# A scan's opening reordered: normalisation ahead of the later squarings, memsets behind the norm

### What is the reference?

```python
x = x + _L0_attn_ref(_layernorm(x, axis=-1), ...)   # the scan
x = x + _L0_xattn_ref(_layernorm(x, axis=-1), ctx_1024, ctx_1024, ...)
...
# inside the scan, B, S, D = 4, 256, 128:
xB = jnp.einsum('bsd,dn->bsn', x, Bm)
def step(h, u_t):
    h = h @ A + u_t
    return (h, h)
h_final, states = lax.scan(step, h0, jnp.swapaxes(xB, 0, 1))
context = jnp.einsum('bsn,dn->bsd', states, W_ctx)
```

### Which lines change?

The norm's tiles on ScalarE follow the copy of the third power instead of the fifth, and the copy of the fourth power follows the normalisation. TensorE squares four times, transposes both halves, multiplies by Bm, and squares the fifth, sixth and seventh time behind the product with Bm, in level 0 and in level 1. ScalarE copies those powers behind its state copies of the same levels. GpSimd waits for VectorE's four normalised tiles before it clears the buffers of the next sublayer.

```diff
-NORM_AFTER = 5
+NORM_AFTER = 4
...
         def _(pool):
+            pool.wait_ge(s.z_vector, NT // 2)
             narrow_prepare(pool, n, cross)
...
-            power_copies(range(1, NORM_AFTER + 1))
+            power_copies(range(1, NORM_AFTER))
             norm_z_scalar(act, k, s, 0)
-            power_copies([NORM_AFTER + 1])
             norm_z_scalar(act, k, s, 1)
-            power_copies(range(NORM_AFTER + 2, LEVELS))
+            power_copies([NORM_AFTER])
             norm_zT_scalar(act, k, s)
             for level in range(LEVELS + 1):
                 act.wait_ge(level_done[1], level + 1)
                 act.activation(hs[:, half(1)], k.ps[:, 3, :], ACT.Copy).then_inc(copied[1], 1)
+                if NORM_AFTER + 1 + level < LEVELS:
+                    power_copies([NORM_AFTER + 1 + level])
...
             norm_tensor(pe, k, s, 0)
-            square(NORM_AFTER + 1)
             norm_tensor(pe, k, s, 1)
-            for level in range(NORM_AFTER + 2, LEVELS):
-                square(level)
             pe.wait_ge(k.weights_loaded, 16)
             for i in range(2):
                 wait_zT(pe, s, i)
                 pe.matmul(k.ps[:, 2 + i, :], W["Bm"], k.zT[:, half(i)], start=True, stop=True,
                           skip_group_check=True).then_inc(level_done[i], 1)
+            square(NORM_AFTER + 1)
...
                     project_ctx("wv0", VALUE_BANKS[level - 1], level - 1)
+                if NORM_AFTER + 2 + level < LEVELS:
+                    square(NORM_AFTER + 2 + level)
```

### What does the profiler show before the change?

The page is one execution under the profiler, slowest core; times in us unless marked ns, Lnnn a source line. Parts: engine busy times, 40 slices in busy tenths (PEclk is TensorE's granted clock), DMA queues, the critical chain, the costliest instruction groups (busy, mean ns, idle before and its releaser), DMA issues. The chain is left out here.

```text
span 660.4 us, 11815 instructions
## 1 busy us (share of the span) xinstructions
PE 562.5 (85%) x4796; PEld 377.8 (57%) x4796; DVE 388.8 (59%) x863; ACT 276.3 (42%) x390; POOL 16.6 (3%) x20
## 2 busy tenths in 40 slices
PE   5964778895999999975778988799999999999784
PEld 3752444443577776662434546486678568667563
DVE  4466768865182594267777845736635653663544
ACT  2442645672465889405546763051133015013112
POOL 5000000000000000040000000000000000000000
PEclk9988878997899999978759998989999999999897
DMA  5000000002900004336000000002200500220001
GB/s 200 1 0 0 2 1 1 1 2 62 327 1 1 1 0 170 128 126 160 1 1 1 2 2 0 1 1 45 51 1 1 94 1 2 52 43 1 2 1 32
DMA packets 24552, 25.17 MB, mean 38 GB/s; under 512 B 2548, under 2 KB 20884, under 8 KB 24212
## 3 DMA queue, kind: packets, MB, share of 16 engines
q1 hardware_dynamic: 24212, 23.43, 12.6%
q10 hardware_dynamic: 288, 1.00, 0.4%
HBM read 19.00 MB, written 5.41 MB: 37 GB/s over the span
## 5 line engine op out<-in xcount | busy, mean ns | idle before, releaser
L1390 PEld LDWEIGHTS ps<-w,hidden 128*128 128x128 f32 x512 | 65.9, 192 | 28.8 <-issue 24.4
L1379 PE MATMUL ps<-zT,w 128*128 128x512 f32 x128 | 67.5, 618 | 1.3 <-DMA w<-in_w 1.3
L1390 PE MATMUL ps<-w,hidden 128*128 128x128 f32 x512 | 66.5, 275 | 1.4 <-ACT hidden L1352 1.4
L1871 DVE SCALAR_TENSOR_TENSOR box_e<-ps,box_e 128x512 f32<-128x512 f32 x64 | 41.0, 684 | 45.1 <-PE ps L1747 45.0
L1818 ACT ACTIVATE box_e<-ps 128x1024 f32<-128x1024 f32 x32 | 32.8, 1024 | 67.0 <-PE ps L1731 66.6
L1352 ACT ACTIVATE hidden<-ps 128x512 f32<-128x512 f32 x64 | 36.4, 597 | 34.7 <-PE ps L1379 34.6
L1805 ACT ACTIVATE box_factors<-ps 128x512 f32<-128x512 f32 x16 | 9.6, 597 | 96.9 <-PE ps L1766 96.9
L974 ACT ACTIVATE cross_e<-ps 128x1024 f32<-128x1024 f32 x32 | 32.6, 1024 | 30.8 <-PE ps L904 30.7
L974 ACT ACTIVATE rotary_e<-ps 128x1024 f32<-128x1024 f32 x32 | 32.8, 1024 | 26.6 <-PE ps L904 26.1
L1856 DVE TENSOR_REDUCE box_top<-ps 128x4 f32<-128x1024 f32 x32 | 38.4, 1214 | 9.1 <-PE ps L1715 8.7
L1320 DVE SCALAR_TENSOR_TENSOR x<-ps,comb,x 128x128 f32<-128x128 f32 x64 | 17.8, 343 | 43.8 <-PE ps L1390 43.7
(11 more groups left out here) (259 smaller groups left out, 955.1 us busy)
## 6 DMA issues: line engine op xcount, KB each, us to landing
pair_features<-box_feat SPq DMA_DIRECT2D x4, 1024.0 KB, 6.0
box_pairs<-pair_features SPq DMA_DIRECT2D x64, 64.0 KB
w<-in_w SPq DMA_DIRECT2D x8, 256.0 KB, 5.6
box_rows<-in_box_rows SPq DMA_DIRECT2D x1, 2048.0 KB, 8.7
wide<-in_wide SPq DMA_DIRECT2D x4, 512.0 KB, 6.1
w<-in_w SPq DMA_DIRECT2D x1, 1536.0 KB, 9.4
box_pairs<-size_waves SPq DMA_DIRECT2D x16, 80.0 KB
weights<-in_weights ACTq DMA_DIRECT2D x1, 844.0 KB, 7.8
```

What stands on the lines that cost most here:

```text
L1379: pe.matmul(k.ps[:, 4 + i % 4, :], w1[:, e, tile(c)], k.zT[:, half(part)], start=True, stop=True).then_inc(hidden_ready, 1)
L1390: mm = pe.matmul(k.ps[:, 2 * (e % 2) + t // 4, tile(t % 4)], h[:, e % 2, c, tile(t)], w2[:, e, c, :], start=(c == 0), stop=(c == FC - 1))
L1871: ins_ = dve.scalar_tensor_tensor(out=part, in0=k.ps[:, G_BANK + 2 * (n % 2) + r, :] .rearrange("p (h q) -> p h q", h=H), scalar=1e-6, in1 ...
```

### How long did it take before?

| what | value |
|---|---|
| time, median of 3 runs | 662.97 us (662.84 to 663.34) |
| profiled execution, its own time | 662.15 us |
| its span | 660.4 us |
| TensorE matmul, busy | 562.5 us, 85% |
| TensorE weight load, busy | 377.8 us, 57% |
| VectorE, busy | 388.8 us, 59% |
| ScalarE, busy | 276.3 us, 42% |
| GpSimd, busy | 16.6 us, 3% |
| mean granted TensorE clock | 0.926 |

### Faster or slower?

The kernel now needs 0.64% less time.

The changed kernel takes 658.91 us (median of 20 runs, 654.87 to 661.42), the kernel before 663.15 us in the same measurement (20 runs, 660.41 to 665.37). The ratio is 0.9936, with a 95% interval of 0.9919 to 0.9952: 3.2 to 5.4 us less.

What follows compares the result with a forecast made beforehand. One chain sets the time: squares, transposes, input projection, levels. Level 0 gains 2.1 to 3.4 us, squares six and seven cost 1.0, net 1.1 to 2.4, taken as 2.0: 661.0 us, range 659.3 to 663.0.

Steps and rivals of the forecast that it cites:

- The start of the product with Bm: On TensorE: squares one to four, then eight transposes, first projection at about 13.8 us instead of 18.55.
- The norm freed of GpSimd's memsets: Start of the norm: with the memsets put behind, it ends about 1.1 us sooner, near 10.2 instead of 11.3.
- the price of the way from the product to level 0: TensorE before level 0: projections two times 1.7 us, square five 0.4 to 0.9, key projection 0.9 to 1.8.
- the denser stream should bring the fast rate earlier: TensorE's rate, roughly doubled near 20.3 us before, should rise earlier; the reason for taking 2.0 us net.
- Squares six and seven in the levels: Inside levels already full on TensorE: four passes of 0.13 each, about 0.5 us per square, 1.0 together.
- The memsets under the copies from PSUM: Memsets run under the zT and scan_h copies, some 8 us from about 11.2; nothing lost there.
- The feared way to the other side: Fast rate no earlier, later phases meet low clock at a worse place: about 664.5 us; slower by over 0.2%: 0.11.

### Why the prediction came out too small

The main cause of the gain: in the new order TensorE reaches the product with Bm 9.30 us after its first matmul instead of 14.18, since squares five to seven, each behind a copy on ScalarE, no longer stand ahead of it and ScalarE's tiles no longer wait for the fifth power. Of those 4.88 us, 0.30 go on the way from the product to level 0 (a square more there, shorter passes against it) and 0.89 on the squares in levels 0 and 1: 3.69 us are left at the output product. The timed difference of 4.2 us (3.2 to 5.4) covers that; what it has beyond 3.69 was not located. The prediction was a gain of 2.0 us, to 661.0 us in a range from 659.3; it had the direction and the mechanism, and one term too dear.

- The start of the product with Bm was right: forecast 13.8 us (squares one to four, then the eight transposes without a wait), measured 14.09 in an execution whose first weights landed 0.42 us later, and 13.65 in a second trace.
- The norm freed of GpSimd's memsets, which the forecast put 1.1 us sooner, was right in size (its first step took 0.17 us instead of 1.31) but carried nothing: with the memsets alone put back the product started 9.25 us after the first matmul, against 9.30, and the kernel took 0.9931 of the time before (0.9904 to 0.9959). TensorE's four squares end later than the first tiles in both.
- **The step that failed is the price of the way from the product to level 0.** It was put at 4.7 to 6.1 us (two halves of 1.7 each, square five 0.4 to 0.9, the key projection 0.9 to 1.8; the prediction's own upper end is 0.1 lower), as if the passes, the single matmul records, stayed long until near the moment of the kernel before. It measured 3.66: 2.32 for the product instead of 3.4, 0.44 for the square, 0.90 for the projection. So the term was 1.0 to 2.4 us too dear, and the product's two halves alone 1.1. The passes became short inside the product: the first entry of the granted clock, at full speed, begins at 15.16 us instead of 20.04. The prediction named this ("the denser stream should bring the fast rate earlier") and still priced the long passes.
- How much of the gain hangs on that rate: with the same kind of added products filling TensorE's waits in both orders, the new order led by 2.88 us (output product 29.52 us after the first matmul against 32.40). So the order is worth about 2.9 us and the earlier short passes the other 0.8, an estimate by subtraction, since the clock's first entry begins 8.80 us after the first matmul in the old order so filled and 7.79 us after it in the new one, and since each kernel was traced once.
- Squares six and seven in the levels, a cost that the forecast put at 0.5 us each, were right: measured 0.89 for both, with TensorE busy throughout (8.70 of 8.70 us in levels 0 to 2).
- The memsets under the copies from PSUM cost nothing, as forecast: the zT copy took 0.69 us beside them. The Trainium skill, "SBUF — State Buffer", section "Who interferes with whom", says that VectorE in a two-port mode and GpSimd exclude each other for a whole instruction, and that VectorE with at most one SBUF input and outside those modes does not contend. The traces fit both: the small TENSOR_SCALAR took 1.31 us and ended as the memset did, and the copy, whose input lies in PSUM, took 0.69. In which mode an instruction ran, no row here shows.
- The feared way to the other side, a worse place of the low clock in later stages, did show in single executions: in the two traced ones of the changed kernel the cross attention took 95.09 and 95.05 us at a granted clock of 0.86, against 93.08 at 0.89 in the one of the kernel before. Over 20 runs it did not take the gain.

In the traces neither half of the reordering does the work alone. Moving only squares six and seven gave 0.71 us at the output product: the product started 2.47 us earlier, but the tiles still waited for the fifth power and the product's passes were long nearly to its end (3.49 us). Bringing only the tiles and transposes forward gave 2.16 us. In the timed runs that second half alone (0.9943 of the time before, 0.9920 to 0.9966) cannot be told from the whole change (0.9936, 0.9919 to 0.9952), so that the squares behind the product add to it rests on the traces.

### What carries over to other kernels?

When serial steps, each waiting for another engine's copy, stand ahead of a stage that has no need of them yet, move them to where TensorE is dense: a square that held up the chain for 1.69 us ahead of the product cost about 0.44 us in the levels. Before pricing moved matmuls, look at how long the same pass takes early and late in the trace; if it differs by two, say from which moment the short price holds, and give the sum for both. A change of order can move that moment: here it came 5 us sooner and saved about 1 us more than forecast. Relieving an engine of a wait (VectorE, 1.1 us) gave nothing here, where another engine was the one that arrived last.

### What did the runs show of the hardware?

- The PEclk column read 1.00 from 4 to 38 us of the kernel before, yet the same 512-column pass took 1,061 ns early and 592 ns late. Up to 20.04 us that 1.00 is not a reading: the trace has no entry of the granted clock ahead of it, and the column counts such time as full. In all eight traces the first entry, at 1.00, the 2.4 GHz level, begins where the passes become short (between 12.23 and 20.04 us). Ahead of it a square of two products held TensorE for 0.85 us (17.70 to 18.55 in the kernel before), behind it for 0.44 (16.41 to 16.85 in the changed one): a ratio of about two, so the early passes fit the 1.2 GHz level.
- Where TensorE idled less beforehand, the passes became short earlier: at 20.04 us in the kernel before and at 13.22 with its waits filled, at 15.16 and 14.66 in the changed kernel and at 12.23 with its waits filled. TensorE's own stream alone did not fix the moment: with the memsets early and the same stream to 0.1 us it came 11.65 us after the first matmul, against 10.36 and 10.29.
- The changed kernel with its waits filled had the lowest ratio of the study, 0.9912 (0.9877 to 0.9946), but its interval overlaps with that of the changed kernel, 0.9936 (0.9919 to 0.9952): that the filling adds there is shown in the trace (0.79 us at the output product) and not in the times.
- The Trainium skill, "TensorE: Matmul & The Clock Gate", section "What's actually happening", has the clock follow how busy the array has been, and calls the number of slow matmuls "run-variable". The first agrees with the filled kernels (13.22 against 20.04 us). On the second, two traces of one kernel agreed (2.48 and 2.45 us for the product), and a third kernel with the same stream differed (3.14), which fits it.
- The cross attention, untouched by the change, took 90.90 to 95.09 us over the eight traces, at a mean granted clock of 0.91 to 0.86. That spread of 4.19 us is about as large as the whole timed gain (4.2 us), so a single pair of profiled executions can hide or fake a change of this size.
